# A perceiver block on eight cores: the selective scan with delta*u in PSUM, its products on VectorE, its turned terms summed one by one on TensorE

**Profile.** One profiled execution on the slowest core, in us unless ns is written; L12 is line 12 of the kernel. 1 busy time (PEld: TensorE's weight loads), 2 busy tenths in 40 slices (PEclk: granted clock), 3 DMA queues, 4 the chain that ended last, 5 costly groups with the idle time before them and its releaser, 6 DMA issues.

```text
span 101.4 us, 1811 instructions; the slowest of 8 cores (99.3 to 101.4 us)
## 1 busy us (share of the span) xinstructions
PE 89.4 (88%) x665; PEld 75.2 (74%) x665; DVE 64.9 (64%) x142; ACT 57.2 (56%) x132; POOL 40.5 (40%) x41
## 2 busy tenths in 40 slices
PE   5947899977999599999999999599598999999990
PEld 2226898867999499999797646346387797889980
DVE  1332293987977388978445874589999830586551
ACT  5200436795570999989995012399927802654530
POOL 3000770999993960000000371999991800000000
DMA  2699999999999891000000000000000000000001
GB/s 59 54 344 264 327 303 287 325 372 279 292 334 296 166 256 71 0 6 0 0 0 0 0 0 0 0 0 6 0 0 0 0 0 0 0 6 0 0 0 52
DMA packets 4025, 10.40 MB, mean 102 GB/s; under 512 B 561, under 2 KB 1330, under 8 KB 3506
## 3 DMA queue, kind: packets, MB, share of 16 engines
q1 hardware_dynamic: 4018, 10.30, 33.9%
HBM read 10.17 MB, written 0.13 MB: 102 GB/s over the span
## 4 chain that ended last, share of the span: by engine, by line
PE 65%; DVE 13%; ACT 8%; DMA 6%; issue 4%; SPq 0%; DVEq 0%
PE ps L397 22%; PE ps L677 7%; DMA wq<-in_wq 6%; PE ps L389 5%; PE ps L617 5%; PE ps L390 4%; PE ps L516 4%; PE ps L476 3%; PE ps L435 3%; PE ps L404 2%; DVE driven L1056 2%; PE ps L704 2%; DVE driven L1058 2%; PE ps L608 2%; DVE terms L1065 2%
## 5 line engine op out<-in xcount | busy, mean ns | idle before, releaser
L972 DVE SCALAR_TENSOR_TENSOR zT<-last_probs,rows,ps 128x256 f32<-128x256 f32 x16 | 7.0, 477 | 6.1 <-PE ps L397 6.1
L347 POOL TENSOR_SCALAR w<-w_raw,sign 128x2048 fp32r<-128x2048 f32 x1 | 2.0, 1970 | 20.4 <-DVE w_raw L990 20.4
L737 ACT ACTIVATE ps<-ps,neg_max 128x257 f32<-128x257 f32 x16 | 7.3, 456 | 3.4 <-DVE neg_max L946 3.4
L397 PE MATMUL ps<-pT_hi,ctx_hi 128*128 128x256 f32 x32 | 6.8, 293 | 2.7 <-DVE pT_lo L962 1.4
L404 PE MATMUL ps<-idle 128*128 128x512 bf16 x25 | 8.0, 465 | 1.2 <-DVE idle L896 1.2
L608 PE MATMUL ps<-driven,tri_b 128*128 128x256 f32 x32 | 7.5, 381 | 1.1 <-DVE driven L1056 1.1
L677 PE MATMUL ps<-h,w 128*128 128x256 f32 x64 | 8.2, 284 | 0.1
L729 ACT CAST qk_hi<-ps 128x512 fp32r<-128x512 f32 x8 | 4.2, 597 | 6.9 <-PE ps L435 6.9
L677 PEld LDWEIGHTS ps<-h,w 128*128 128x128 f32 x64 | 7.8, 188 | 0.5 <-DVE h L1101 0.3
L608 PEld LDWEIGHTS ps<-driven,tri_b 128*128 128x128 f32 x32 | 5.9, 190 | 2.7 <-issue 1.8
L758 ACT ACTIVATE w<-k,sign 128x1024 fp32r<-128x1024 uint8 x5 | 6.3, 1266 | 2.4 <-DMA k<-in_k 2.4
(11 more groups left out here) (156 smaller groups left out, 244.8 us busy)
## 6 DMA issues: line engine op xcount, KB each, us to landing
ctxT_raw<-in_ctxT SPq DMA_DIRECT2D x4, 258.0 KB, 10.0
wq<-in_wq SPq DMA_DIRECT2D x2, 512.0 KB, 7.3
wkT<-in_wk SPq DMA_DIRECT2D x2, 512.0 KB, 8.4
ctx_raw<-in_ctx SPq DMA_DIRECT2D x4, 256.0 KB, 10.7
wv<-in_wv SPq DMA_DIRECT2D x1, 1024.0 KB, 14.8
wo<-in_wo SPq DMA_DIRECT2D x1, 1024.0 KB, 16.8
k<-in_k SPq DMA_DIRECT2D x1, 1024.0 KB, 18.7
a_rows<-in_a_rows SPq DMA_DIRECT2D x1, 1024.0 KB, 13.9
```

The lines of the kernel that those rows point to most:

```text
L397: last = pe.matmul(dst, lhs[i](k), rhs[j](k), start=(n == 0), stop=(n == 5))
L737: last = act.activation(exps, exps, ACT.Exp, bias=neg_max[:, u % PB, gi:gi + 1], accum_out=row_sum[:, u % PB, gi:gi + 1])
L972: last = dve.scalar_tensor_tensor(zT[:, c, half * H // 2:(half + 1) * H // 2, b * L:(b + 1) * L], last_probs[u % 2][:].rearrange("p (h q) ...
```

**Old kernel.**

| | us |
|---|---|
| median of 3 runs (device time of the slowest core) | 104.13 (103.3 to 104.9) |
| the profiled execution's device time | 103.39 |
| its span on the slowest core (core 0) | 101.4 |
| spans of the eight cores | 99.3 to 101.4 |
| TensorE busy in the span | 89.4 |
| VectorE / ScalarE / GpSimd busy | 64.9 / 57.2 / 40.5 |

**Task.**

```python
x_dbl = x @ W_x                      # x: layer-normed rows
delta, B, C = x_dbl[..., :64], x_dbl[..., 64:80], x_dbl[..., 80:]
delta = softplus(delta @ W_dt + b_dt)
dA = einsum('bld,dn->bldn', delta, -exp(A_log))
dB_u = einsum('bld,bld,bln->bldn', delta, u, B)
dA_shift = concatenate([dA[:, 1:], zeros_like(dA[:, :1])], axis=1)
dA_cumsum = exp(flip(cumsum(flip(dA_shift, axis=1), axis=1), axis=1))
xs = cumsum(dB_u * dA_cumsum, axis=1) / (dA_cumsum + 1e-12)
y = einsum('bldn,bln->bld', xs, C) + u * D
out = x_in + y @ W_out + b_out
```

**Change tried.**

- `du` is made by VectorE, right behind delta, and lies in PSUM bank 5 (`DU`) and no longer in SBUF.
- All four driven products run on VectorE, whole (`driven_by`), each reading w from SBUF and `du` from PSUM. Its order becomes: driven 0, driven 1, terms of chunk 0, driven 2, driven 3, terms of chunks 1 to 3. GpSimd has no driven product.
- GpSimd makes the logarithms of chunk 2 as well as of chunk 3, one behind the other, ahead of `masked_b(2)` and `masked_b(3)`; TensorE makes only those of chunk 1. `a_rows` grows from 2 to 3 chunks, and `diag` shrinks from 2 chunks to 1.
- The pairwise additions are gone, on VectorE and on GpSimd. TensorE turns all 16 terms in its transpose mode and accumulates them in one bank (`Y` = 0), each chunk behind the numerators of the next.
- Each chunk has its own tile for the inverse, so that ScalarE's `logs` no longer wait for terms.

Cut to its core:

```diff
-tri_b_ready ar_summed w_ready l_ready inv_w_ready driven_dve driven_pool num_summed terms_ready term_ready part_dve part_pool
+tri_b_ready ar_summed w_ready l_ready inv_w_ready driven num_summed terms_ready term_ready
...
-        a_rows, diag = in_ctx_raw([("a_rows", [P, 2, DC, NCH, P], F32), ("diag", [P, DC, NS - 2 * NCH, P], F32)])
+        a_rows, diag = in_ctx_raw([("a_rows", [P, 3, DC, NCH, P], F32), ("diag", [P, DC, NCH, P], F32)])
-        x1, x1b, xn2, sp, delta, du, xn2T, rT, tri_b = in_ctx(
-            [(n, [P, D], F32) for n in ("x1", "x1b", "xn2", "sp", "delta", "du")]
+        x1, x1b, xn2, sp, delta, xn2T, rT, tri_b = in_ctx(
+            [(n, [P, D], F32) for n in ("x1", "x1b", "xn2", "sp", "delta")]
...
-        inv_w = [inv_w0, inv_w1]
-        parts_of_y = in_probs([(f"part{c}", [P, 2, D], F32) for c in range(CH - 1)])
+        (inv_w2,) = in_probs([("inv2", [P, DC, NCH, P], F32)])
...
         w0_raw, *sums = in_ctxT([("w0_raw", [P, DC, F], F32)] + [
-            (n, [P, 2, P], F32) for n in ("whole0", "whole1", "low_sums0", "low_sums1")])
-        whole, low_sums = sums[:2], sums[2:]
+            (n, [P, 2, P], F32) for n in ("whole0", "whole1", "low_sums0", "low_sums1")] + [("inv3", [P, DC, NCH, P], F32)])
+        whole, low_sums, inv_w3 = sums[:2], sums[2:4], sums[4]
+        inv_w = [inv_w0, inv_w1, inv_w2, inv_w3]
...
-        NUM_BANK = [4, 5, 6, 2, 3]
+        NUM_BANK = [4, 6, 1, 2, 3]
+        DU, Y = 5, 0
...
-                pool.tensor_tensor(diag[:, c], spread(ident, 1, NS - 2 * NCH), spread(aT[:, c, NCH:NS - NCH], 2, P), ALU.mult) \
+                pool.tensor_tensor(diag[:, c], spread(ident, 1, NCH), spread(aT[:, c, NCH:2 * NCH], 2, P), ALU.mult) \
                     .then_inc(sig["diag_ready"], 1)
...
             masked_b(0)
-            pool.wait_ge(sig["delta_ready"], 1)
-            pool.tensor_tensor(du[:], delta[:], xn2[:], ALU.mult).then_inc(sig["du_ready"], 1)
-            for c in range(1, CH):
-                masked_b(c)
+            masked_b(1)
 
             pool.wait_ge(sig["a_rows_ready"], 1)
             pool.wait_ge(sig["rows_ready"], 1)
-            pool.tensor_tensor(w[CH - 1][:], a_rows[:, 1], spread(r_rows[:].rearrange("p (c d) -> p c d", c=DC), 2, NCH),
-                               ALU.mult).then_inc(sig["last_logs"], 1)
-            pool.wait_ge(sig["du_ready"], 1)
-
-            du_wide = spread(du[:].rearrange("p (c d) -> p c d", c=DC), 2, NCH)
-            pool.wait_ge(sig["w_ready"], 4)
-            pool.tensor_tensor(driven[2][:, 0], w[2][:, 0], du_wide[:, 0], ALU.mult).then_inc(sig["driven_pool"], 1)
-            pool.wait_ge(sig["w_ready"], 5)
-            pool.tensor_tensor(driven[3][:], w[3][:], du_wide, ALU.mult).then_inc(sig["driven_pool"], 1)
-            for c in range(1, CH - 1):
-
-                pool.wait_ge(sig["terms_ready"], c + 1)
-                pool.wait_ge(sig["term_ready"], (NCH - 1) * (c + 1))
-                pool.tensor_tensor(parts_of_y[c][:], terms[c][:, 0:2], terms[c][:, 2:4], ALU.add) \
-                    .then_inc(sig["part_pool"], 1)
+            for c in range(2, CH):
+                pool.tensor_tensor(w[c][:], a_rows[:, c - 1], spread(r_rows[:].rearrange("p (c d) -> p c d", c=DC), 2, NCH),
+                                   ALU.mult).then_inc(sig["last_logs"], 1)
+            for c in range(2, CH):
+                masked_b(c)
...
-            def decay_logs(c):
-
-                if c == 2:
-                    pe.wait_ge(sig["w_ready"], DC)
-                    pe.wait_ge(sig["rows_ready"], 1)
+            def decay_logs():
+
                 for k in range(DC):
-                    pe.matmul(bank(2 * (c % 2) + k), rT[:, k, :],
-                              diag[:, k, (c - 1) * NCH:c * NCH, :].rearrange("p n d -> p (n d)"),
+                    pe.matmul(bank(2 + k), rT[:, k, :], diag[:, k].rearrange("p n d -> p (n d)"),
 
             def numerators(c):
 
                 pe.wait_ge(sig["tri_b_ready"], c + 1)
-                if c < 3:
-                    pe.wait_ge(sig["driven_dve"], c + 1)
-                if c >= 2:
-                    pe.wait_ge(sig["driven_pool"], c - 1)
+                pe.wait_ge(sig["driven"], c + 1)
                 for i in range(2):
                     half = 2 * c + i
...
-            def turn_and_add(part, end=False):
-
-                for c in range(DC):
-                    last = pe.matmul(bank(c, P), part[:, c * P:(c + 1) * P], ident, start=False, stop=end)
+            def turn_terms(c):
+
+                for n in range(NCH):
+                    if n < NCH - 1:
+                        pe.wait_ge(sig["term_ready"], (NCH - 1) * c + n + 1)
+                    else:
+                        pe.wait_ge(sig["terms_ready"], c + 1)
+                    for k in range(DC):
+                        last = pe.matmul(bank(Y, P, k * P), terms[c][:, n, k * P:(k + 1) * P], ident, is_transpose=True,
+                                         start=False, stop=(c == CH - 1 and n == NCH - 1), skip_group_check=True)
                 return last
 
-            decay_logs(1)
-            decay_logs(2)
+            decay_logs()
+            pe.wait_ge(sig["diag_d_ready"], DC)
+            for c in range(DC):
+                pe.matmul(bank(Y, P, c * P), diag_d[:, c, :], xn2T[:, c, :], start=(c == 0), stop=False,
+                          skip_group_check=True)
             numerators(0)
             numerators(1)
+            turn_terms(0)
             numerators(2)
-
-            pe.wait_ge(sig["diag_d_ready"], DC)
-            for c in range(DC):
-                pe.matmul(bank(c, P), diag_d[:, c, :], xn2T[:, c, :], start=True, stop=False)
-            pe.wait_ge(sig["part_dve"], 1)
-            for i in range(2):
-                turn_and_add(parts_of_y[0][:, i, :])
+            turn_terms(1)
             numerators(3)
-            pe.wait_ge(sig["part_pool"], 1)
-            for i in range(2):
-                turn_and_add(parts_of_y[1][:, i, :])
-            for n in range(NCH):
-                if n == 2:
-                    pe.wait_ge(sig["part_pool"], 2)
-                    for i in range(2):
-                        turn_and_add(parts_of_y[2][:, i, :])
-                if n < NCH - 1:
-                    pe.wait_ge(sig["term_ready"], (NCH - 1) * (CH - 1) + n + 1)
-                else:
-                    pe.wait_ge(sig["terms_ready"], CH)
-                last = turn_and_add(terms[CH - 1][:, n, :], end=(n == NCH - 1))
+            turn_terms(2)
+            last = turn_terms(CH - 1)
             last.then_inc(sig["y_turned"], 1)
...
-                elif c == CH - 1:
-                    act.wait_ge(sig["last_logs"], 1)
+                elif c >= 2:
+                    act.wait_ge(sig["last_logs"], c - 1)
                     act.activation(flat(w[c]), flat(w[c]), ACT.Exp, scale=-1.0).then_inc(sig["w_ready"], 1)
                 else:
-                    act.wait_ge(sig["ar_summed"], 2 * c)
-                    two_banks = ps[:, 2 * (c % 2):2 * (c % 2) + 2, :].rearrange("p c n -> p (c n)")
-                    act.activation(flat(w[c]), two_banks, ACT.Exp, scale=-1.0).then_inc(sig["w_ready"], 1)
+                    act.wait_ge(sig["ar_summed"], DC)
+                    act.activation(flat(w[c]), ps[:, 2:4, :].rearrange("p c n -> p (c n)"), ACT.Exp, scale=-1.0) \
+                        .then_inc(sig["w_ready"], 1)
 
             def logs(c):
 
                 act.wait_ge(sig["w_ready"], c + 2)
-                if c >= 2:
-                    act.wait_ge(sig["terms_ready"], c - 1)
-                act.activation(flat(inv_w[c % 2]), flat(w[c]), ACT.Ln, bias=eps[:, 1:2]).then_inc(sig["l_ready"], 1)
+                act.activation(flat(inv_w[c]), flat(w[c]), ACT.Ln, bias=eps[:, 1:2]).then_inc(sig["l_ready"], 1)
...
-                    some = inv_w[c % 2][:, :, i * n:(i + 1) * n, :]
+                    some = inv_w[c][:, :, i * n:(i + 1) * n, :]
                     act.activation(some, some, ACT.Exp, scale=-1.0).then_inc(sig["inv_w_ready"], 1)
...
-            for c in range(2, CH):
-                logs(c)
-                inverses(c)
+            logs(2)
+            inverses(2)
+            logs(3)
+            inverses(3)
             act.wait_ge(sig["y_turned"], 1)
-            act.copy(yT[:], ps[:, 0:DC, 0:P]).then_inc(sig["yT_ready"], 1)
+            act.copy(yT[:].rearrange("p c n -> p (c n)"), bank(Y, D)).then_inc(sig["yT_ready"], 1)
...
             dve.tensor_tensor(delta[:], bank(6, D), sp[:], ALU.max).then_inc(sig["delta_ready"], 1)
+            dve.wait_ge(sig["delta_ready"], 1)
+            dve.tensor_tensor(bank(DU, D), delta[:], xn2[:], ALU.mult).then_inc(sig["du_ready"], 1)
...
             dve.wait_ge(sig["du_ready"], 1)
-            for c in range(2):
+
+            def driven_by(c):
                 dve.wait_ge(sig["w_ready"], c + 2)
-                dve.tensor_tensor(driven[c][:], w[c][:], du_wide, ALU.mult).then_inc(sig["driven_dve"], 1)
```

(18 more changed lines are left out.)

**Effect.** The edit saved 3.1% of the run time.

| | before | after |
|---|---|---|
| median device time of 4 runs, us | 104.12 (103.3 to 104.9) | 100.92 (99.94 to 102.69) |
| ratio | | 0.969, 95% interval 0.964 to 0.974 |
| forecast | | 100.5 (99.3 to 102.4), faster |

What follows compares the result with a forecast made beforehand. No single engine bounds the scan; VectorE's slow products delay ScalarE and TensorE. ScalarE -2.2 and turning -1.3 make -3.48, giving 99.9 us from the profiled execution, 100.65 from the median; predicted 100.5, range 99.3 to 102.4.

Steps and rivals of the forecast that it cites:

- Sum: Scan's end: closes at 80.36 and not 83.84, -3.48 us; time 99.9 or 100.65 by base, predicted 100.5.
- Products: VectorE's four whole products in the scan: 1.2 us each with delta*u in PSUM, no turns with GpSimd.
- delta*u: VectorE, right behind delta: waits for GpSimd's second mask, ends at 65.42, and costs +0.33 us on the path.
- ScalarE: Logarithms, decays and inverses of the scan: run without a stop from 66.14 to 78.66, gaining 2.2 us.
- GpSimd: Its two logarithms: 2.33 us each, done at 69.4 and 71.7, ahead of need by 0.9 and 0.6.
- Turning: TensorE at the scan's end: transposes step 0.11, end 0.52 us behind the last term and not 1.82, so -1.3.
- Additions: VectorE's list in the scan: the addition is gone, with no price of its own.
- Covers: Hidden costs: larger `a_rows` load and its 2.8 us exponential cost 0, covered by waits; 0.9 without that cover.
- (a): Rival, scan: VectorE's products still take turns with GpSimd; -0.6, so 103.5 us. Chance 5 in 100.
- (b): Rival, VectorE: a product reading PSUM is dear, 1.91 us each; 102.3 us. Chance 8 in 100.
- (c): Rival: GpSimd's logarithms bound the scan at 3.35 us each, ScalarE 1.45 late; 101.95 us. Chance 8 in 100.
- (d): Rival: TensorE's clock falls at the scan's end; 102.3 us, or 107.4 if down through the MLP's middle. 4 in 100.

Runs made afterwards that it cites:

- experiment 10: The changed kernel itself, measured again: stretch from delta to TensorE's first x1c product 16.29 or 16.30 us, time 99.87 us, ratio 0.967 to the kernel before.
- experiment 1: Changed kernel with delta*u back in SBUF: stretch from delta to first x1c product 19.56 us against 16.29; ratio 0.996 to the kernel before.
- experiment 5: Kernel before, with only VectorE's products reading delta*u from PSUM: stretch from delta to first x1c product 19.08 us against 19.94.
- experiment 4: Changed kernel with GpSimd's second mask waiting until delta*u is made: stretch from delta to first x1c product 16.07 us against 16.29; time 99.23, ratio 0.963.
- experiment 2: Changed kernel with two alternating inverse tiles again: stretch from delta to first x1c product 16.29 us, as in the changed kernel; ratio 0.961 to the kernel before.
- experiment 8: Changed kernel with GpSimd's mask of chunk 2 put between its two logarithms: stretch from delta to first x1c product 16.92 us, 0.63 more.
- experiment 3: Changed kernel with turning as plain products, not transpose mode: stretch from delta to first x1c product 19.41 us against 16.29; ratio 0.997 to the kernel before.
- experiment 9: Kernel before with delta*u in PSUM for VectorE's products, transposes for turning, and no additions: stretch from delta to first x1c product 16.59 us (17.84 with additions).

**Why the prediction was right, and where it was not.**

Set on the axis of before (1.60 subtracted from core 1's times), point by point:

- **Sum.** -3.48 was forecast for the close of the scan (80.36), -3.65 is measured (80.19); the time is 0.4 above 100.5. That the time came this near is in part chance: delta started 0.8 later in the first profile after than before, in the mean over the cores, and the same kernel measured 99.87 in experiment 10, against 99.9 and 100.65 as the two bases of the sum.
- **Products.** 1.2 forecast, 1.21 to 1.22 measured, four alike. Taking turns as the cause of the old 1.9 and 3.2 is shown by experiment 1 and, in the kernel before itself, by experiment 5. The Trainium skill, SBUF — State Buffer, Who interferes with whom, says that a VectorE instruction with two SBUF inputs contends with a GpSimd one that reads SBUF, and one with a single SBUF input does not; experiments 1 and 5 agree (2.60 us for an addition begun 0.34 behind GpSimd's product).
- **delta*u.** It ends at 65.41 (65.42 forecast), 0.28 behind the mask. But the step of +0.33 was too large: L1022 starts 0.09 before `du` has ended (66.92 against 67.01), so the cost on the path is 0.23 (65.32 and not 65.09), and 0.22 by experiment 4. I had put the end of one operation where the start of the next belongs.
- **ScalarE.** Decay 0 at 66.03 (66.14 forecast), logarithm 2 at 74.08 (74.20), last half done at 78.53 (78.66); no stop. Size right, one reason wrong: the step "with a tile for each chunk nothing holds ln2 and ln3" credits the tiles, and experiment 2 finds them worth 0. The terms being early does it.
- **GpSimd.** Logarithms done at 71.76 (71.7). Slack 0.4 where I gave 0.6: ScalarE takes the second at 72.19, and experiment 8 finds the same.
- **Turning.** A step is 0.11, and the end came 0.49 behind the last term (0.52). Two things were wrong. The 32 that it read in the earlier trace rows are records, two for each product: 32 transposes replace 20 products, not 32. And it did not see how much hangs on the transposes. It booked 1.3 us for the tail; experiment 3 shows 3.1 lost without them, for then TensorE has no pause from the turning of chunk 0 on.
- **Additions.** The prediction says only that VectorE's is gone and puts no price on it; it had taken 1.11 before. Behind fast products, with GpSimd's own product beside it, it took 2.60; taking the additions off was the change's third part, worth 1.25 in experiment 9.
- **Covers.** The A_log load landed 15.8 after its issue on core 1 (I allowed 20.9), its exponential took 2.78 (2.8 forecast), and ScalarE still waited 2.90 for the statistics: cost 0.
- **Rivals.** (a) did not come, and experiment 1 prices it at 3.27; I had 2.8 over my forecast (83.2 against 80.36). (b), (c) did not come. (d) did not come: the granted clock was 1.00 on all eight cores through the 32 transposes of the scan. The Trainium skill, TensorE: Matmul & The Clock Gate, Part 4: PE-mode transpose, says that transposes don't count as activity the way products do; in this trace they did no harm. Core 3's 0.979 was lost between 5 and 15 us, in the attention's start.

**What to carry to other kernels.**

Where VectorE and GpSimd run side by side, look for pairs of operations that both read two SBUF tiles: unequal durations for equal shapes give them away, and one operand in PSUM (or another place in the list) ends it. But follow the stall: in the kernel before, fast products alone gave 0.86 us, for the next two-input operation took over the wait. And when everything around an engine's list gets faster, its order must be set anew: 0.9 us here hung on where 8 transposes and one opened sum stood.

**What was not expected of the hardware.**

In experiment 1 VectorE's slow products left TensorE idle for 2.27 or 2.28 us in the scan on every core. On five of eight cores its granted clock then fell; behind the same pause, core 2's stayed, and those of cores 3 and 4. The windows view of core 7, the columns being the stretch and its length, PE's busy time and instructions, PEclk, DMA share, GB/s:

```profile
68.00:72.00 4.00, 1.73 (x10) 0.99 0.00 0
72.00:78.00 6.00, 5.16 (x14) 0.50 0.01 3
78.00:80.00 2.00, 2.00 (x12) 0.82 0.00 0
```

And the same of core 2, whose clock stayed:

```profile
66.00:70.00 4.00, 1.73 (x10) 1.00 0.02 4
70.00:76.00 6.00, 4.52 (x24) 1.00 0.00 0
76.00:78.00 2.00, 2.00 (x14) 1.00 0.00 0
```

At 0.50, which is 1.2 GHz, for six us, the stretch was 21.36 against 19.56: the clock loss of rival (d), with a price of 1.8. Cores 0 and 5 paid 1.7; cores 1 and 6 were at 0.50 for a shorter time and still had 19.56. The changed kernel has the same transposes, its longest wait of TensorE in the stretch is 0.66, and no core lost clock there. So the fall goes with the longer pauses and not with the transposes; but why three cores kept theirs behind the same pause is open.
